# Selective scan: three groups through TensorE, four direct pairs, state copies and output on other engines

**Profile.** The page is one execution under the profiler, slowest core; times in us unless marked ns, Lnnn a source line. Parts: engine busy times, 40 slices in busy tenths (PEclk is TensorE's granted clock), DMA queues, the critical chain, the costliest instruction groups (busy, mean ns, idle before and its releaser), DMA issues. The chain is left out here.

```text
span 3124.2 us, 42536 instructions; the slowest of 8 cores (3110.1 to 3124.2 us)
## 1 busy us (share of the span) xinstructions
PE 2389.8 (76%) x13873; PEld 1219.7 (39%) x13873; DVE 2504.4 (80%) x2821; ACT 2249.8 (72%) x4231; POOL 2007.8 (64%) x937
## 2 busy tenths in 40 slices
PE   7666767767776676777776666776999999977776
PEld 3222222222222222222222222343699999943323
DVE  6669999999999999989999997675566666568883
ACT  2278877878888787877878775366476766659993
POOL 3279999988999899999999987000455555400001
PEclk9878887887888777777788887998999999989998
DMA  5053534435444353544435342002444444100000
GB/s 201 38 131 88 126 100 100 123 79 124 102 109 115 88 132 84 123 102 105 118 94 124 87 103 71 18 1 63 105 86 86 86 86 86 35 13 1 1 1 7
DMA packets 145021, 260.56 MB, mean 83 GB/s; under 512 B 22664, under 2 KB 81688, under 8 KB 143264
## 3 DMA queue, kind: packets, MB, share of 16 engines
q1 hardware_dynamic: 144800, 257.85, 34.3%
HBM read 112.40 MB, written 11.14 MB: 40 GB/s over the span
## 5 line engine op out<-in xcount | busy, mean ns | idle before, releaser
L1062 POOL TENSOR_TENSOR h<-h,c_rep 128x1024 f32<-128x1024 f32 x512 | 1197.8, 2364 | 121.5 <-ACT state L900 121.4
L721 PE MATMUL ps_inflow<-common_sb,ub_tok 128*128 128x128 f32 x2048 | 382.1, 330 | 285.4 <-DVE h L1032 284.5
L738 PE MATMUL ps_y<-h,common_sb 128*32 128x512 f32 x2048 | 589.5, 752 | 8.7 <-POOL h L1062 8.6
L1032 DVE TENSOR_TENSOR_SCAN h<-da_sb,state,ps_inflow 128x512 f32<-128x512 f32 x448 | 546.1, 1259 | 51.1 <-ACT da_sb L941 30.6
L1032 DVE TENSOR_TENSOR_SCAN h<-ps_da,state,h 128x512 f32<-128x512 f32 x448 | 547.1, 1262 | 39.9 <-issue 35.0
L645 POOL TENSOR_TENSOR h<-xt,b_rep 128x1024 f32<-128x1024 f32 x160 | 458.4, 2865 | 72.8 <-DMA xt<-poly 68.3
L721 PEld LDWEIGHTS ps_inflow<-common_sb,ub_tok 128*128 128x128 f32 x2048 | 268.7, 166 | 589.3 <-DVE h L1032 306.2
L2049 DVE TENSOR_TENSOR z_lo<-s_ps_z,z_hi 128x512 fp32r<-128x512 f32 x512 | 318.0, 683 | 196.0 <-ACT z_hi L2020 196.0
L889 ACT ACTIVATE ub_tok<-u_rows,b_tok 128x256 f32<-128x256 f32 x1024 | 452.9, 497 | 3.9 <-ACT u_rows L851 0.4
L2020 ACT ACTIVATE z_hi<-s_ps_z 128x512 fp32r<-128x512 f32 x512 | 265.1, 606 | 156.5 <-PE s_ps_z L1965 156.5
L900 ACT ACTIVATE state<-h 128x2 f32<-128x2 f32 x512 | 102.4, 200 | 343.6 <-DVE h L1032 342.5
(11 more groups left out here) (354 smaller groups left out, 4029.7 us busy)
## 6 DMA issues: line engine op xcount, KB each, us to landing
d_rep<-delta SPq DMA_DIRECT2D x512, 128.0 KB, 3.1
xt<-poly SPq DMA_DIRECT2D x512, 128.0 KB, 3.0
c_rep<-staged_bc SPq DMA_DIRECT2D x128, 256.0 KB
phi_in<-phi_table SPq DMA_DIRECT2D x128, 256.0 KB, 5.1
b_rep<-staged_bc SPq DMA_DIRECT2D x64, 256.0 KB
x_in<-x_rows SPq DMA_DIRECT2D x128, 64.0 KB, 4.8
xt<-in_x_cm_dram SPq DMA_DIRECT2D x8, 512.0 KB, 7.5
m_plus<-in_m_plus_dram SPq DMA_DIRECT2D x4, 1024.0 KB, 5.1
```

Of the source, the lines that this page charges most:

```text
L721: mm = pe.transpose(ps_r[f][:, i * P:(i + 1) * P], ub[hf][:, i, f * QUADS + q, :], identity)
L738: pe.matmul(ps_y[part * DB:(part + 1) * DB, f, :], cm("sum4"), h[x % HR][:, f, :], start=False, stop=(n >= PAIRS - KINDS * QUADS + KINDS * ...
L1032: dve.tensor_tensor_scan(h[x % HR][:, f, order], da[v % RING][:, order], inflow, start, ALU.mult, ALU.add).then_inc(scanned, 1)
L1062: pool.tensor_tensor(h[x % HR][:, :, :], h[x % HR][:, :, :], halves(c_rep[:, g, :], 2), ALU.mult).then_inc(hc_ready, 1)
```

**Starting point.**

- time, median of 3: 3127.07 us (3123.05 to 3136.3)
- profiled execution, its own time: 3126.02 us
- span of its slowest core: 3124.2 us, cores 3110.1 to 3124.2 us
- busy: PE, DVE, ACT, POOL: 76%, 80%, 72%, 64% of the span
- first and last state copy of the scan: 176.5 and 1935.3 us
- scans on VectorE: 512 pairs x 2; 1259 and 1262 ns each
- GpSimd's product by C: 512, 2364 ns each
- queue's transfers: 257.85 MB, 34.3% of 16 DMA engines
- mean granted TensorE clock: 0.862

**Task.**

```python
xc = silu(conv(xi) + conv_b)                      # 256 channels x 64 x 64
xs = [rows, columns, rows reversed, columns reversed]     # K = 4, L = 4096
dts, Bs, Cs = split(einsum('bkdl,kcd->bkcl', xs, x_proj_w), [8, 24])
delta = softplus(einsum('bkrl,kdr->bkdl', dts, dt_w) + dt_b)
def step(h, (d_t, x_t, B_t, C_t)):
    dA = exp(d_t[..., None] * As)
    h = dA * h + (d_t * x_t)[..., None] * B_t[:, :, None, :]
    y = einsum('bkdn,bkn->bkd', h, C_t)
    return h, y
y = scan(step) + Ds * xs                          # then the four directions are summed
```

**Patch.** Three of the four groups of states are turned, where it was two. The four direct pairs stand at positions 0, 4, 8 and 12 of a step, all computed by GpSimd into two buffers of their own, and VectorE computes none. The inflow takes four PSUM banks by turns; a turned pair's decay lies in SBUF, a direct pair's in PSUM. The ring of states tiles has 6 places, TensorE's sum follows 5 pairs behind (3 before), VectorE writes the output, and GpSimd copies the end states of two pairs in one instruction. The convolved input is stored in DRAM in row and column order, and chunks of it are loaded for each step; the skip term enters `ps_y` as a product with a diagonal. The loads are issued in another order, each with the wait for its own last reader.

```diff
-HALF = PAIRS // 2
-KINDS = 2
-POOL_N = (2, 4, 6, 10, 14)
-DVE_PAIRS = HALF - len(POOL_N)
+GROUP = (0, 1, 1, 1, 0, 1, 2, 2, 0, 2, 2, 3, 0, 3, 3, 3)
+QUAD = (0, 0, 1, 2, 1, 3, 0, 1, 2, 2, 3, 0, 3, 1, 2, 3)
+DIRECT_N = (0, 4, 8, 12)
+TURNED = PAIRS - len(DIRECT_N)
 POOL_LEAD = 4
-NEXT = 8
-HR = 8
-RING = 4
-LAG = 3
-PUT = 3
+HR = 6
+LAG = 5
+PUT = HR - 1
 LEAD = 1
...
+                def keep(c):
+
+                    act.wait_ge(half_done, 2 * c + 2)
+                    act.dma_start(xc_maps[0][:, :, c * CH:(c + 1) * CH],
+                                  xc[:, :, c * ROWS:(c + 1) * ROWS, :].rearrange("p f h w -> p f (h w)")).then_inc(rows_kept, 16)
+                    act.activation(xc_cols[:, :, :, c * ROWS:(c + 1) * ROWS].rearrange("p f w h -> p f h w"),
+                                   xc[:, :, c * ROWS:(c + 1) * ROWS, :], ACT.Copy).then_inc(cols_ready, 1)
...
+        def decay(t, n, f):
+
+            return da_sb[turned_before(t, n) % 2 * 2 + f] if is_turned(n) else ps_even[f]
+
+        def inflow_bank(n, f):
+
+            return (ps_odd if n % 2 else ps_even)[f]
+
...
                             pe.wait_ge(y_added, t)
-                        else:
-                            pe.wait_ge(y_started, 1 + CB)
                         for half in range(2):
-                            pe.matmul(ps_y[:, half, :], identity, piece(y, t, half), start=True, stop=False)
+                            if t < CB:
+                                pe.wait_ge(skip_ready, 3)
+                                pe.wait_ge(weigh_loaded[t % 2], 16 * (t // 2 + 1))
+                                mm = pe.matmul(ps_y[:, half, :], skip[:, half, :], xw[t % 2][:, half, :], start=True, stop=False)
+                            else:
+                                mm = pe.matmul(ps_y[:, half, :], identity, piece(y, t, half), start=True, stop=False)
+                        mm.then_inc(y_begun, 1)
                     pe.wait_ge(hc_ready, x + 1)
-                    hf, q = place_of(n)
+                    q = QUAD[n]
                     for f in range(2):
                         part = (q + QUADS // 2 * f) % QUADS
                         pe.matmul(ps_y[part * DB:(part + 1) * DB, f, :], cm("sum4"), h[x % HR][:, f, :],
-                                  start=False, stop=(n >= PAIRS - KINDS * QUADS + KINDS * q + 1)).then_inc(y_summed, 1)
-
-                def turn_high(c):
-
-                    if c >= 2:
-                        pe.wait_ge(y_started, c)
-                    part = xc[:, 1, c * ROWS:(c + 1) * ROWS, :]
-                    for lo, hi in ((0, P // 2), (P // 2, P)):
-                        mm = pe.matmul(ps_y[lo:hi, c % 2, :], identity[:, P // 2 - lo:P - lo], part, start=True, stop=True)
-                    mm.then_inc(high_turned, 1)
-
-                for c in range(CB):
-                    turn_high(c)
+                                  start=False, stop=(n == last_of(QUAD, q))).then_inc(y_summed, 1)
+
                 project(0)
                 turn_b(0)
...
-                            save(x - 1)
-                        if n == PUT and t:
-                            put_y(t - 1)
-                        if n < NEXT:
-                            scale_turned(t, 1, part_of(QN * TILES, n, NEXT))
-                        elif n >= NEXT + 2 and t + 1 < T:
-                            if n in (10, 12):
-                                copy_u(t + 1, (10, 12).index(n))
-                            scale_turned(t + 1, 0, part_of(QN * TILES, n - NEXT - 2, PAIRS - NEXT - 2))
+                            if is_turned(n):
+                                if turned_before(t, n) >= 2:
+                                    act.wait_ge(scanned, 2 * two_turned_back(x) + f + 1)
+                            elif x >= 2:
+                                act.wait_ge(scanned, 2 * (x - 2) + f + 1)
+                            act.activation(decay(t, n, f)[:, :], d_rep[:, q, f, :], ACT.Exp,
+                                           scale=neg_a[:, t // CB, f, GROUP[n] * QUADS + q:GROUP[n] * QUADS + q + 1]).then_inc(da_ready, 1)
                         prepare(n, t)
-                save(T * PAIRS - 1)
-                put_y(T - 1)
+                        if n < 6:
+                            scale_turned(t, 2, part_of(QN * TILES, n, 6))
+                        elif n < 11:
+                            scale_turned(t, 3, part_of(QN * TILES, n - 6, 5))
+                        elif n >= 12 and t + 1 < T:
+                            if n in (12, 14):
+                                copy_u(t + 1, (12, 14).index(n))
+                            scale_turned(t + 1, 1, part_of(QN * TILES, n - 12, 4))
...
                 def scan(t, n):
 
                     x = t * PAIRS + n
                     order = slice(None) if t // CB < 2 else slice(None, None, -1)
                     if not is_turned(n):
-                        wait_direct(dve, t, n)
+                        dve.wait_ge(dbx_ready, direct_before(t, n + 1))
                     for f in range(2):
                         v = 2 * x + f
                         dve.wait_ge(da_ready, v + 1)
                         if is_turned(n):
                             dve.wait_ge(turned, 2 * turned_before(t, n) + f + 1)
-                            inflow = ps_r[f][:, order]
+                            inflow = inflow_bank(n, f)[:, order]
                         else:
-                            inflow = h[x % HR][:, f, order]
+                            inflow = direct[direct_before(t, n) % 2][:, f, order]
                         if x >= HR:
                             dve.wait_ge(y_summed, 2 * (x - HR) + f + 1)
                         start = 0.0
                         if t % CB:
-                            dve.wait_ge(state_saved, x - PAIRS + 1)
+                            dve.wait_ge(state_saved, (x - PAIRS) // 2 + 1)
                             start = state[:, f, n:n + 1]
-                        dve.tensor_tensor_scan(h[x % HR][:, f, order], da[v % RING][:, order], inflow, start,
+                        dve.tensor_tensor_scan(h[x % HR][:, f, order], decay(t, n, f)[:, order], inflow, start,
                                                ALU.mult, ALU.add).then_inc(scanned, 1)
+
...
+                def put_y(t):
+
+                    dve.wait_ge(y_summed, (t + 1) * 2 * PAIRS)
+                    if t == 0:
+                        dve.wait_ge(cols_stored, 16)
+                    dve.tensor_copy(piece(y, t), grid(ps_y[:, :, :])).then_inc(y_added, 1)
...
+                def scale_direct(t, n):
+
+                    x, v = t * PAIRS + n, direct_before(t, n)
+                    q = QUAD[n]
+                    if v >= 2:
+                        pool.wait_ge(scanned, 2 * (x - 2 * PAIRS // len(DIRECT_N)) + 2)
+                    pool.wait_ge(u_loaded[q], 16 * QN * (t + 1))
+                    pool.wait_ge(b_loaded, 16 * (t + 1))
+                    pool.tensor_tensor(direct[v % 2][:, :, :], u_rep[:, q], halves(b_rep[:, :], 2), ALU.mult).then_inc(dbx_ready, 1)
+
+                scale_direct(0, 0)
                 for t in range(T):
                     for n in range(PAIRS):
-                        x, g = t * PAIRS + n, group_of(n)
+                        x, g = t * PAIRS + n, GROUP[n]
+                        last = CH - 1 if t // CB < 2 else 0
+                        if n % 2 == 0:
+                            pool.wait_ge(scanned, 2 * (x + 1) + 2)
+                            pool.tensor_copy(state[:, :, n:n + 2],
+                                             h_all[:, x % HR:x % HR + 2, :, last].rearrange("p s f -> p f s")).then_inc(state_saved, 1)
                         later, nn = divmod(n + POOL_LEAD, PAIRS)
-                        if nn in POOL_N and t + later < T:
-                            scale_direct(pool, t + later, nn).then_inc(pool_dbx_ready, 1)
+                        if nn in DIRECT_N and t + later < T:
+                            scale_direct(t + later, nn)
                         pool.wait_ge(c_loaded[g], 16 * (t + 1))
-                        pool.wait_ge(state_saved, x + 1)
+                        pool.wait_ge(state_saved, x // 2 + 1)
                         pool.tensor_tensor(h[x % HR][:, :, :], h[x % HR][:, :, :], halves(c_rep[:, g, :], 2),
                                            ALU.mult).then_inc(hc_ready, 1)
...
+                def load_weigh(t):
+
+                    if t >= 2:
+                        sp.wait_ge(u_ready, 2 * (t - 1))
+                        if t - 2 < CB:
+                            sp.wait_ge(y_begun, t - 1)
+                    sp.dma_start(xw[t % 2][:, :, :], part_of_map(t)).then_inc(weigh_loaded[t % 2], 16)
...
+                def load_u(t, q):
+
+                    sp.wait_ge(u_ready, 2 * t + 2)
+                    if t:
+                        sp.wait_ge(dbx_ready, direct_before(t - 1, DIRECT_N[q] + 1))
+                    replicate(u_rep, u, q, u_loaded)
+
```

(129 more changed lines are left out.)

128 lines of the change are left out of this document (65 added, 63 removed).

**After the run.** The kernel now needs 2.6% more time.

The changed kernel takes 3215.59 us (median of 4 runs, 3203.27 to 3268.53); before, 3127.36. The ratio is 1.0265 (95% interval 1.0219 to 1.0312): 2.65% slower, where 3.2% faster was forecast. The profiled execution took 3203.27 us, and its slowest core spans 3201.2 us against 3124.2.

A forecast was written before the change was run, and what follows sets the result against it. GpSimd was taken to bound the scan, at 50 us of a 52.1 us step. Saving 3.0 us in each of 32 steps is 96 us, plus 4 us at the start: 3127 - 100 = 3027 us, range 2985 to 3070.

The forecast's parts named there:

- the coupling of the engines: In each scan step, the round trip through TensorE's sum to the ring: GpSimd's 50 us fill 96%, giving 52.1 us.
- the start: Before the first projection, skip products go, but stored and reloaded maps cost about as much; 4 us in favour.
- The busy times: Per scan step: VectorE about 44.8 us, GpSimd 50, ScalarE 46, TensorE 46 to 47; GpSimd first.
- its output copy: In the scan, VectorE gains the output copy, 1.5 us as ScalarE does it.
- The forecast's strongest way to the other side: In the scan, GpSimd copies cost about 1 us each, shallower ring stalls VectorE: step 56.5 us, 3170 us; chance 0.06.
- tiny GpSimd copies: Eight per scan step on GpSimd, taken at 0.2 to 0.3 us each, 2 us in all; 1 us in the rival.

**Why the prediction was wrong.**

**Main cause: the ring of states tiles, six places with the sum five pairs behind.** The forecast was a step of 52.1 us and 3027 us in all; the step was 56.4 us and the kernel took 3215.59. The forecast allowed the coupling of the engines 4% of the step, 2.1 us over GpSimd's 50. Measured, the scans waited 6.1 us per step for TensorE to free a place, about half of it where the output is handed over: VectorE copies it (1.89 us in the steps read), TensorE puts it back into its sum (3.78 us) and only then adds the first states (1.92 us), against one scan pair of 2.4 us that may go on meanwhile. With eight places (the direct products written into the ring, whose two buffers pay for it, and everything else of the change kept) those waits were zero from 300 to 1800 us, the step fell from 56.4 to 54.6 us, that of the kernel before (54.7), and the kernel came from 2.65% slower to 0.18% slower. With six places and the sum four pairs behind instead of five the step was 55.1 us and the kernel 0.62% slower.

**The step that failed** is "with the round trip from GpSimd through TensorE's sum to the ring of six I allow 96%". It took the busiest engine's share of before, 93%, and raised it, although the change took two of the eight places and put the sum two pairs further behind. Measured, the busiest engine filled 85% of the step: GpSimd 47.6 us and ScalarE 48.1 of 56.5. The order around the hand-over was in the diff: the output copy stands just before the scan of pair 5, pair 6 needs the place of pair 0, and the sum of pair 0 stands behind the copy and the put-back. Its length was to be had from the trace of before as well, whose put-back takes 3.6 to 3.8 us in most steps.

The ring explains most of the slowing against before (57 us in the steps), but not the whole miss. Of 189 us between forecast and measurement, 57 go with it (1.8 us in 32 steps), 13 with the early load of B once the ring has eight places, about 17 with the start, and 67 (2.1 us a step) stay open. The other 35 lie outside these means over the cores, in the slowest core and in the slower executions.

**The busy times were near, TensorE's apart.** VectorE was forecast at 44.8 us per step and had 45.9 (its output copy was sized right, 1.5 us in the median); ScalarE 46 and had 48.1, which makes it and not GpSimd the busiest; GpSimd 50 and had 47.6, as its direct product fell from 2831 to 2360 ns; TensorE 46 to 47 and had 41.5, at a granted clock of 0.87 instead of 0.81. These shares alone are no forecast of the time: four engines at 73 to 85% each, in program order, filled a longer step than two at 93%.

**Third turned group.** Blaming it would be the obvious reading, for it brings all the added work. It isn't the cause of the slowing: it stayed whole in the kernel with eight places. With eight places, B loaded earlier and the column store behind the first loads, the kernel is 0.8% faster than before, with a step of 54.2 us. Leaving out 15 of ScalarE's 48 weighings per step on top of that left the step at 54.2 us, in one execution. So the remaining 2.1 us to the forecast are not the work of those weighings. Whether they are the turns that stand behind the output's hand-over on TensorE, the load of delta, or GpSimd's wait for the sum (2.6 us per step) is open, and so is the share of the third group's turns in them: no run had two turned groups in the new order.

**The load of B** was not thought of. It stood behind sixteen transfers of delta and its product with x in the issue order, and GpSimd waited for it 29 times in 32 steps, 108 us without the first wait. Loading it earlier alone moved the step from 56.4 to 55.9 us, since the scans still waited for the sum; the kernel was then 1.54% slower than before.

**The start** was forecast at 4 us in favour and is 13 us against (192.8 as the mean of the six undisturbed cores, less 2.4 for the later reading, against 177.7). The 4 MB store of the column map, issued 0.8 us before the first 0.5 MB load, made that load take 18.0 us; with the store behind the first loads it took 5.9, and the scan began 13 us earlier. With eight places and B loaded early too it began at 176.2 us as the mean of the cores, less the same 2.4 some 4 us earlier than before: without the store and the late load, the forecast's 4 us were there.

**The forecast's strongest way to the other side** was that a shallower ring stalls VectorE and that tiny GpSimd copies cost 1 us each; it gave a step of 56.5 us, 3170 us, and slower by over 0.5% a chance of 6%. Its step was met (56.4) partly by luck: the ring was in it, at 1.8 us, but the copy costs 190 ns and not 1 us, near the forecast's own 0.2 to 0.3. And 6% was too little: when a change takes two of eight places and adds two pairs of distance, that is a term of the sum, not a tail.

**What to carry to other kernels.**

Busy time per step says which engine could bound a kernel; here the time came from waits through a ring on top of it. When a change balances engines and shrinks a ring or lengthens the distance to the reader that frees it, count, at the one place per step where the order is interrupted (here the output's hand-over), the work in front of the freeing instruction against the pairs that may still run. And look in the issue order for a load that a whole engine waits for in program order, behind loads with late waits of their own.

**What the runs showed of the hardware.**

A copy of 128 x 4 elements on GpSimd takes 190 ns in the median, no more than ScalarE's 128 x 2 copy of before (199 ns). In the kernel before, a 128 x 1024 product of two SBUF tiles on VectorE took 1.22 us at 163 us, while GpSimd did nothing, and 2.32 us on average from 300 to 1800 us, where GpSimd multiplies beside it; the same product on GpSimd took 2.34 us at 169 us, its first.

When VectorE's products were gone, GpSimd's direct ones went from 2831 to 2360 ns, while its products by C stayed at 2365. And taking 154 of 1321 busy us from ScalarE moved the step by nothing: its waiting for the load of delta grew by 113 us, that for VectorE's scans by 40.
